# A fused Mamba scan and mixture-of-experts layer on one core: shifted ring rows, a table of PSUM banks, and delta finished in PSUM

## The chip, the cores and the metric

The kernel runs on one core of a Trainium2 chip. The metric is the device time of one execution in microseconds (us). The core has TensorE (PE, its weight loads shown apart as PEld), VectorE (DVE), ScalarE (ACT), GpSimd (POOL) and SyncE (SP), which here only starts DMAs. Each takes its own instructions in order; they wait for each other through semaphores.

## What is computed

```python
x = x + mamba(layernorm(x))           # x: 2 x 4096 x 256
x = x + ffn(layernorm(x))

# mamba: D_INNER 512, D_STATE 16, two branches with the same u and z
x, z = split(hidden @ in_proj_w.T)
u = silu(causal_conv1d(x, conv_w) + conv_b)                 # 4 taps
dt, B, C = split(u @ x_proj_w.T)      # per branch
delta = softplus(dt @ dt_proj_w.T + dt_bias)
h = exp(delta * A) * h + delta * u * B                      # scan over time
y = sum_n(h * C) + D * u
out = ((y1 - y2) * silu(z)) @ out_proj_w.T

# ffn: 8 experts, hidden width 512; every expert is computed, the two best are weighted
t = rmsnorm(x)
for e in range(8):
    acc += combine[:, e] * (gelu(t @ W1[e].T + b1[e]) @ W2[e].T + b2[e])
```

## The kernel before

**Tiling.** The 8192 tokens are worked on in 16 chunks (`NCH`) of 512 tokens (`T`), the two sequences in turn. A chunk's scan has 512 channels x 2 branches x 16 states = 128 tiles (`TILES`) of 128 partitions x 512 columns; a tile holds 32 channels x 4 states. Four tiles make a unit, so a chunk has 32 units (`UNITS`), and the loop over the units of a chunk is written out in every engine's program. Beside the scan of chunk c the same loop carries the convolution and projections of chunk c+1 and the experts of chunk c-1 (units 0 to 7) and c (units 8 to 31), four units to an expert: two with first-layer matmuls (`w1`), two with the second layer (`w2`).

**One unit of the scan.** The ring `ring` (line 188) holds `RING` = 5 units of four rows. DVE (units 0, 3, 4, 7, ...: `ON_DVE`) or GpSimd (the others) writes delta\*u\*B into the four rows (`b_product`, lines 785 and 994). ScalarE computes exp(delta\*A) into one of three PSUM banks (`decay`, line 634), at most three tiles ahead of the scan. DVE scans each row in place (`scans`, line 796). ScalarE saves the last column of each row as the start of that sequence's next chunk (`keep_last`, line 627: one copy for each pair of rows, between the decays). GpSimd then multiplies the rows in place by C (`c_product`, line 1006: two products of two rows), each after the wait for that pair's `keep_last` (semaphore `carried`, line 1015). TensorE sums the products over states into `ybank` two units later (`nsum`, line 403), and DVE gates the sum every eighth unit (`gated`, line 812).

**Delta.** For each of the eight groups of a chunk (quarter q of the channels, branch br) TensorE computes dt in unit `DT_AT` (2, 4, 10, 13, 16, 22, 26, 30). ScalarE takes |dt|, exp, ln into `dd` (`dt_act`, line 617), and DVE, at the end of the following unit, adds max(dt, 0) and multiplies by u, both results in SBUF (`dt_dve`, line 776). SyncE spreads `dd` over the partitions of `rep` with 16 DMAs (`spread_group`).

**PSUM banks.** Four banks (`bank0` to `bank3`) serve all other matmuls. `place_uses` (line 126) gives the 91 uses of a chunk to the banks in turn, in the order in which TensorE comes to them (`unit_uses`, line 88). A use may start when the use before it in the same bank was read out (`wait_free`, line 269).

**Order.** Nothing is scheduled by a program: each engine's order is written by hand in its loop over units (PE from line 505, ACT 703, DVE 942, POOL 1066, SP 1149). ScalarE's table for exp and ln is swapped out and in around each GELU (`ffn_act`, lines 660 and 661), once in four units. In the second half of a unit's loop body ScalarE reads what TensorE made in that unit (`ffn_act`, `x_act`, `dt_act`), and only then comes to the fourth decay of the next unit.

## Time and profile before

| | |
|---|---|
| device time, three runs | 4926.19, 4928.4, 4928.5 us (median 4928.4) |
| the profiled execution | 4928.08 us |
| its span | 4926.2 us (1.9 us lie outside) |
| busy share PE, DVE, ACT, POOL | 78, 82, 63, 76% |
| TensorE clock granted, mean | 0.889 of full |
| 16 chunks | 290 us each, about 46 us ahead and 230 us behind them |

The profile page gives busy time by engine and the costliest groups of instructions by source line. The timeline and the windows show one stretch of time. In each such row the number in brackets is the time for which the engine stood idle before the instruction, with the engine and line that ended the wait.

### The profile page before, as it was taken

To read this page: it belongs to the slowest core of one execution; us is meant where nothing else is said; L and a number is where in the kernel's file an instruction comes from. 1 tells how busy PE (TensorE), PEld (TensorE's weight loads), DVE (VectorE), ACT (ScalarE), POOL (GpSimd) and SP (SyncE) were. 2 spreads that over 40 slices of the span, in tenths; PEclk is the share of its full clock that TensorE was granted. 3 is DMA by queue.
4 is the path that set the end of the run, shared out by engine and by line. 5 is a ranking of instruction groups with operands and counts; after the bars stand their busy time and mean duration, and the time that the engine had idled before them with its cause. 6 is when DMAs were issued, how large, how long until landed. Compare 5 with 4: busy or idle time off the path is not lost. (4 is left out here: it accounts for less than half of the span.)

```text
span 4926.2 us, 55458 instructions
## 1 busy us (share of the span) xinstructions
PE 3861.6 (78%) x13450; PEld 1892.9 (38%) x13450; DVE 4030.0 (82%) x4160; ACT 3105.2 (63%) x5192; POOL 3719.9 (76%) x1644
## 2 busy tenths in 40 slices
PE   4787877777788777878877887787878878787877
PEld 2334333433434333343433334343333434333344
DVE  5798888979888887988889798888879888897910
ACT  3676666667666666766666676666667666666733
POOL 3697787969778786977879697787868778796810
PEclk7898998989889888989989898898989889898979
DMA  4353353535344353534435353443535344353511
GB/s 129 88 129 97 100 125 91 130 89 127 97 104 121 95 124 88 129 97 108 119 90 129 89 131 93 106 119 94 128 90 129 91 108 119 90 135 90 127 41 51
DMA packets 210633, 521.89 MB, mean 106 GB/s; under 512 B 45914, under 2 KB 73186, under 8 KB 210116
## 3 DMA queue, kind: packets, MB, share of 16 engines
q1 hardware_dynamic: 210244, 517.63, 41.3%
q8 instruction: 131, 2.15, 0.2%
q14 instruction: 258, 2.11, 0.1%
HBM read 235.26 MB, written 11.67 MB: 50 GB/s over the span
## 5 line engine op out<-in xcount | busy, mean ns | idle before, releaser
L1017 POOL TENSOR_TENSOR ring<-ring,BC 128x1024 f32<-128x1024 f32 x1024 | 2437.4, 2402 | 885.1 <-ACT h L632 883.9
L809 DVE TENSOR_TENSOR_SCAN ring<-dA,h,ring 128x512 f32<-128x512 f32 x2048 | 2482.3, 1262 | 444.6 <-ACT dA L645 443.7
L645 ACT ACTIVATE dA<-rep,Asc 128x512 f32<-128x512 f32 x2051 | 1392.0, 685 | 655.9 <-DVE ring L809 630.0
L436 PE MATMUL bank<-tT,w1b 128*128 128x512 f32 x2208 | 1205.2, 695 | 431.0 <-DVE acc L837 243.6
L445 PE MATMUL bank<-w2b,g 128*128 128x256 f32 x4288 | 1098.0, 414 | 220.1 <-ACT g L660 119.4
L1003 POOL TENSOR_TENSOR ring<-rep,BC 128x2048 f32<-128x2048 f32 x257 | 1178.6, 4586 | 54.7 <-DMA rep<-dd 54.7
L445 PEld LDWEIGHTS bank<-w2b,g 128*128 128x128 f32 x4288 | 876.6, 209 | 539.6 <-issue 288.6
L436 PEld LDWEIGHTS bank<-tT,w1b 128*128 128x128 f32 x2208 | 465.5, 222 | 1147.0 <-issue 900.3
L411 PE MATMUL ybank<-ring,sel 128*32 128x512 f32 x4096 | 651.5, 650 | 215.4 <-DVE zs L818 130.2
L655 ACT ACTIVATE g<-bank,b 128x512 f32<-128x512 f32 x536 | 352.4, 678 | 478.6 <-PE bank L436 478.6
L792 DVE TENSOR_TENSOR ring<-rep,bank 128x2048 f32<-128x2048 f32 x257 | 581.8, 2264 | 35.9 <-DMA rep<-dd 19.5
L837 DVE SCALAR_TENSOR_TENSOR acc<-bank,comb,acc 128x256 f32<-128x256 f32 x552 | 235.5, 467 | 207.6 <-PE bank L445 207.6
L632 ACT COPY h<-ring 128x2 f32<-128x2 f32 x1024 | 193.1, 189 | 253.3 <-DVE ring L809 244.2
L421 PE MATMUL bank<-dbl,bsel 32*128 32x512 f32 x514 | 305.6, 675 | 52.1 <-DVE acc L886 52.1
L411 PEld LDWEIGHTS ybank<-ring,sel 128*32 128x32 f32 x4096 | 94.2, 110 | 616.9 <-issue 356.8
L783 DVE TENSOR_TENSOR dd<-dd,u 128x512 f32<-128x512 f32 x130 | 289.6, 2228 | 4.5
L660 ACT ACTIVATE g<-g 128x2048 f32<-128x2048 f32 x134 | 256.0, 1910 | 1.5
L770 DVE SCALAR_TENSOR_TENSOR bank<-xpad,convw,bank 128x512 f32<-128x512 f32 x136 | 101.4, 745 | 150.9 <-ACT bank L593 148.3
L660 ACT ACT_TABLE_LOAD x138 | 177.1, 1283 | 6.4
L623 ACT ACTIVATE dd<-bank 128x512 f32<-128x512 f32 x130 | 77.3, 594 | 162.7 <-PE bank L400 162.7
L661 ACT ACT_TABLE_LOAD x138 | 177.1, 1283 | 2.5
L400 PE MATMUL bank<-dbl,dtw 32*128 32x512 f32 x260 | 144.6, 639 | 37.4 <-DVE acc L837 36.6
(116 smaller groups left out, 2323.8 us busy)
## 6 DMA issues: line engine op xcount, KB each, us to landing
rep<-dd SPq DMA_DIRECT2D x2064, 128.0 KB, 2.3
w1b<-in_w SPq DMA_DIRECT2D x138, 512.0 KB, 3.6
w2b<-in_w SPq DMA_DIRECT2D x138, 512.0 KB, 3.5
BC<-bc_rows SPq DMA_DIRECT2D x268, 256.0 KB, 7.4
xln<-in_x SPq DMA_DIRECT2D x18, 512.0 KB, 5.3
out<-acc SPq DMA_DIRECT2D x18, 512.0 KB, 4.2
x<-in_x SPq DMA_DIRECT2D x17, 512.0 KB, 6.1
bc_rows<-dbl SPq DMA_DIRECT2D x17, 128.0 KB, 2.3
```

Source lines behind the costliest of these rows:

```text
L411: ins = pe.matmul(ybank[D32 * jj:D32 * (jj + 1), :], sel[:, br, :], ring[:, slot(pu, jj), :], start=(br == 0 and ng == 0), stop=(br == BR ...
L421: ph.full(pe.matmul(ph.tile(("bt", un))[:, :], bsel[rows, ng, :], dbl[rows, k, :], start=True, stop=True), ("bt", un))
L436: ins = pe.matmul(ps[:, :], w1b[:, k, tok(hb)], tT[:, k, :], start=(k == 0), stop=(k == KD - 1))
L445: ins = pe.matmul(ps[:, i * DM:(i + 1) * DM], g[:, hb, tok(tb)], w2b[:, hb * DM:(hb + 1) * DM], start=(hb == 0), stop=(hb == HB - 1))
L645: act.activation(dA[DA_BANK[i]][:, :], rep[:, un // UG % 2, jj, 0, :], ACT.Exp, scale=Asc[:, a:a + 1]).then_inc(dA_done, 1)
L655: ins = act.activation(g[:, hb, :], ph.tile(name)[:, :], ACT.Identity, bias=b1[:, e, hb:hb + 1])
L660: act.activation(g[:, :, :], g[:, :, :], ACT.Gelu).then_inc(g_done, 1)
L783: dve.tensor_tensor(dd[:, br, 1, :], delta, u[:, k, q, :], ALU.mult).then_inc(dt_done, 1)
L792: ins = dve.tensor_tensor(ring[:, slot(pu, 0):slot(pu, 0) + N4, :], rep[:, un // UG % 2, :, 1, :], brow_tile, ALU.mult)
L809: dve.tensor_tensor_scan(s, dA[DA_BANK[i]][:, :], s, h[:, k, i:i + 1], ALU.mult, ALU.add).then_inc(scan_done, 1)
L1003: pool.tensor_tensor(ring[:, slot(pu, 0):slot(pu, 0) + N4, :], rep[:, un // UG % 2, :, 1, :], row, ALU.mult).then_inc(b_pool, 1)
L1017: pool.tensor_tensor(s, s, row, ALU.mult).then_inc(hc_done, 1)
```

## The change

Five things are changed; the values computed are the same.

- A ring row has 513 columns. B products and scan states lie in columns 1 to 512 (`states`), C products are written to columns 0 to 511 (`products`), which TensorE reads. Column 512 keeps the last state. `c_product` no longer waits for `carried`; whoever writes new B products into the slot waits for it instead (`ring_free`). `keep_last` is one copy of four columns after the four decays.
- The banks of the loop come from `place_loop`: each use goes to the bank that has the earliest expected release, by a table of guesses in units (`freed_about`).
- Delta is finished in the PSUM bank: DVE writes max(dt, 0) + ln(...) back into the bank, multiplies from there by u into `dd`, and ScalarE copies delta from the bank to `dd` in the next unit (`delta_act`), which frees the bank. DVE's step stands between the second and the third scan of a unit instead of at the unit's end. SyncE waits for ScalarE's copy.
- The residual additions (`out_dve`) are taken out of `ln2_dve`: one in unit 3 and one in unit 4, each after two scans, instead of both in unit 4.
- The two comparisons that mark the chosen experts are one instruction of 64 columns. Several waits for buffers are merged to one per bank.

```diff
@@
+def freed_about(un, name):
+
+    return {"bt": un + 1.3, "out": un + 1.9, "w2": un + 2, "b2": un + 2, "x": un + 1.7, "dt": un + 2.2,
+            "lg": un + 1.3}.get(name[0], un + 1.2)
+
+
+def place_loop():
+
+    free = [0.0] * NBANK
+    for _ in range(2):
+        count, place = [0] * NBANK, {}
+        for un in range(UNITS):
+            for name in unit_uses(un):
+                b = min(range(NBANK), key=lambda n: free[n])
+                place[name] = (b, count[b])
+                count[b] += 1
+                free[b] = freed_about(un, name)
+        free = [t - UNITS for t in free]
+    return place, count
...
-        ring = sb("ring", [P, RING * NG, T])
+        ring = sb("ring", [P, RING * NG, T + 1])
...
             eng.wait_ge(nsum_done, NSUM0 + UNITS * 2 * c + last + 1)
+            eng.wait_ge(carried, KEPT0 + 1 + UNITS * 2 * c + last + 1)
...
+        def states(un, jj, n=1):
+
+            return ring[:, slot(un, jj):slot(un, jj) + n, 1:T + 1]
+
+        def products(un, jj, n=1):
+
+            return ring[:, slot(un, jj):slot(un, jj) + n, 0:T]
...
+            def delta_act(n, q, br, ph):
+
+                act.wait_ge(du_done, BR * (n + q) + br + 1)
+                ph.free(act.copy(dd[:, br, 0, :], ph.tile(("dt", q, br))[:, :]), ("dt", q, br))
...
-                act.wait_ge(scan_done, SCAN0 + NG * (2 * UNITS * cc + pu) + 2 * (half + 1))
-                s0, first = slot(pu, 2 * half), NG * un + 2 * half
-                act.copy(h[:, k, first:first + 2], ring[:, s0:s0 + 2, T - 1]).then_inc(carried, 1)
+                act.wait_ge(scan_done, SCAN0 + NG * (2 * UNITS * cc + pu + 1))
+                act.copy(h[:, k, NG * un:NG * (un + 1)],
+                         states(pu, 0, NG)[:, :, T - 1]).then_inc(carried, 1)
...
-                        keep_last(cc, pu, 0)
-                        decay(nxt, NG * nun, DBANKS - 1)
-                        keep_last(cc, pu, 1)
-                        decay(nxt, NG * nun + DBANKS - 1, 1)
+                        decay(nxt, NG * nun, DBANKS)
+                        keep_last(cc, pu)
+                        if un - 1 in DT_AT:
+                            q, br = DT_AT[un - 1]
+                            delta_act(NB * (c if q else c + 1), q, br, ph)
...
                 dve.wait_ge(sp_ln, BR * (n + q) + br + 1)
-                ins = dve.scalar_tensor_tensor(delta, ph.tile(("dt", q, br))[:, :], 0.0, delta, ALU.max, ALU.add)
-                ph.free(ins, ("dt", q, br))
-                ph.wait_freed(dve, ("dt", q, br))
-                dve.tensor_tensor(dd[:, br, 1, :], delta, u[:, k, q, :], ALU.mult).then_inc(dt_done, 1)
+                v = ph.tile(("dt", q, br))[:, :]
+                chain.link(dve.scalar_tensor_tensor(v, v, 0.0, delta, ALU.max, ALU.add))
+                dve.tensor_tensor(dd[:, br, 1, :], v, u[:, k, q, :], ALU.mult).then_inc(du_done, 1)
...
-                for k in range(2):
-                    ins = dve.tensor_tensor(eq[:, k, :, :], iota[:, :].unsqueeze(1).to_broadcast([P, TB, E]),
-                                            i8[:, :, k].unsqueeze(2).to_broadcast([P, TB, E]), ALU.is_equal)
-                ins.then_inc(top_done, 1)
+                dve.tensor_tensor(eq[:, :, :, :], iota[:, :].unsqueeze(1).unsqueeze(1).to_broadcast([P, 2, TB, E]),
+                                  i8[:, :, 0:2].rearrange("p t k -> p k t").unsqueeze(3).to_broadcast(
+                                      [P, 2, TB, E]), ALU.is_equal).then_inc(top_done, 1)
...
                         scans(cc, pu, (0, 1), ph)
+                        if un - 1 in OUT_AT:
+                            out_dve(c, OUT_AT.index(un - 1), ph)
                         if un == LN2_AT:
                             ln2_dve(c, ph, chain)
                         if un - 1 in X_AT:
                             conv_dve(c + 1, 1 - k, X_AT.index(un - 1), ph, chain)
+                        if un - 1 in DT_AT:
+                            q, br = DT_AT[un - 1]
+                            dt_dve(NB * (c if q else c + 1), q, br, k if q else 1 - k, ph, chain)
                         scans(cc, pu, (2, 3), ph)
...
-                    pool.wait_ge(carried, KEPT0 + 2 * (2 * UNITS * cc + pu) + half + 1)
-                    s = ring[:, slot(pu, 2 * half):slot(pu, 2 * half) + 2, :]
-                    pool.tensor_tensor(s, s, row, ALU.mult).then_inc(hc_done, 1)
+                    pool.tensor_tensor(products(pu, 2 * half, 2), states(pu, 2 * half, 2), row,
+                                       ALU.mult).then_inc(hc_done, 1)
```

**Where instructions stand.** DVE in units 3 and 4, before: the last two scans of unit 3, the second-layer sum of the expert into `acc`, delta (`dd`), two scans of unit 4, then both residual additions (`x2`).

```order
L809 SCALAR_TENSOR_TENSOR ring<-dA0,h,ring 128x512
L279 ISA
L834 ISA
L837 SCALAR_TENSOR_TENSOR acc<-bank3,comb,acc 128x256
L283 ISA
L837 SCALAR_TENSOR_TENSOR acc<-bank3,comb,acc 128x256
L779 ISA
L780 SCALAR_TENSOR_TENSOR dd<-bank0,dd 128x512
L283 REGISTER_ALU
L783 TENSOR_TENSOR dd<-dd,u 128x512
```

The same place after: the first two scans of unit 3, one residual addition, delta in `bank3`, and only then the third scan.

```order
L845 SCALAR_TENSOR_TENSOR ring<-dA1,h,ring 128x512
L880 REGISTER_ALU
L298 REGISTER_ALU
L883 TENSOR_TENSOR x2<-x2,bank0 128x512
L816 ISA
L818 SCALAR_TENSOR_TENSOR bank3<-bank3,dd 128x512
L342 REGISTER_ALU
L819 TENSOR_TENSOR dd<-bank3,u 128x512
L844 REGISTER_ALU
L845 SCALAR_TENSOR_TENSOR ring<-dA2,h,ring 128x512
```

Delta moved ahead of two scans and of the expert's sum, and the first residual addition moved a unit forward.

TensorE in units 12 and 13, before: the biases of the second layer (`b2`), the first layer of expert 1 (`w1b`), the B row (`bsel`), the sum over states, the other half of the first layer.

```order
L489 MATMUL bank0<-b2,x2 128x256 x2
L489 MATMUL bank1<-b2,x2 128x256 x2
L434 ISA
L436 MATMUL bank2<-tT,w1b 128x512 x2
L275 REGISTER_ALU
L436 MATMUL bank3<-tT,w1b 128x512 x2
L275 REGISTER_ALU
L421 MATMUL bank0<-dbl,bsel 128x512
```

The same after:

```order
L519 MATMUL bank0<-b2,x2 128x256 x2
L294 REGISTER_ALU
L519 MATMUL bank3<-b2,x2 128x256 x2
L464 ISA
L466 MATMUL bank2<-tT,w1b 128x512 x2
L294 REGISTER_ALU
L466 MATMUL bank1<-tT,w1b 128x512 x2
L294 REGISTER_ALU
L451 MATMUL bank1<-dbl,bsel 128x512
```

The order is the same; the first `w1b` pair now follows the convolution's bank instead of the one that the expert's sum frees at the end of unit 12, and the B row follows a `w1b` use that ScalarE reads out, instead of a `b2` use that DVE reads out at the end of unit 13.

ScalarE in one unit (20, then the `w1` copy), before:

```order
L645 ACTIVATE dA2<-rep,Asc 128x512
L630 ISA
L632 COPY h<-ring 128x2
L644 REGISTER_ALU
L645 ACTIVATE dA0<-rep,Asc 128x512
L644 REGISTER_ALU
L645 ACTIVATE dA1<-rep,Asc 128x512
L630 REGISTER_ALU
L632 COPY h<-ring 128x2
L644 REGISTER_ALU
L645 ACTIVATE dA2<-rep,Asc 128x512
```

and after:

```order
L679 ACTIVATE dA2<-rep,Asc 128x512
L678 REGISTER_ALU
L679 ACTIVATE dA0<-rep,Asc 128x512
L678 REGISTER_ALU
L679 ACTIVATE dA1<-rep,Asc 128x512
L678 REGISTER_ALU
L679 ACTIVATE dA2<-rep,Asc 128x512
L664 ISA
L665 COPY h<-ring 128x4
L689 ACTIVATE g<-bank1,b1 128x512
```

The two small copies became one, behind the last decay.

## Rows read from the trace of the kernel before

**Rows 1.** The page's span and part 1: busy time by engine.

```profile
span 4926.2 us, 55458 instructions
PE 3861.6 (78%) x13450; PEld 1892.9 (38%) x13450; DVE 4030.0 (82%) x4160; ACT 3105.2 (63%) x5192; POOL 3719.9 (76%) x1644
```

**Rows 2.** Windows of one chunk: us, busy time by engine, clock, DMA.

```profile
2393.00:2577.00 184.00, 142.09 (x509) 72.39 (x509) 152.29 (x166) 120.34 (x203) 133.40 (x66) 0.87 0.33 86
2577.00:2683.00 106.00, 89.36 (x304) 39.78 (x303) 98.97 (x93) 70.28 (x122) 100.80 (x38) 0.92 0.61 150
```

**Rows 3.** Groups of instructions: busy us, mean ns | idle before, releasers.

```profile
L809 DVE TENSOR_TENSOR_SCAN ring<-dA,h,ring 128x512 f32<-128x512 f32 x2048 | 2482.3, 1262 | 444.6 <-ACT dA L645 443.7 <-DVE ring L792 0.3 <-issue 0.2
L1017 POOL TENSOR_TENSOR ring<-ring,BC 128x1024 f32<-128x1024 f32 x1024 | 2437.4, 2402 | 885.1 <-ACT h L632 883.9
L1003 POOL TENSOR_TENSOR ring<-rep,BC 128x2048 f32<-128x2048 f32 x257 | 1178.6, 4586 | 54.7 <-DMA rep<-dd 54.7
...
L783 DVE TENSOR_TENSOR dd<-dd,u 128x512 f32<-128x512 f32 x130 | 289.6, 2228 | 4.5
...
L632 ACT COPY h<-ring 128x2 f32<-128x2 f32 x1024 | 193.1, 189 | 253.3 <-DVE ring L809 244.2
...
L770 DVE SCALAR_TENSOR_TENSOR bank<-xpad,convw,bank 128x512 f32<-128x512 f32 x136 | 101.4, 745 | 150.9 <-ACT bank L593 148.3
...
L780 DVE SCALAR_TENSOR_TENSOR dd<-bank,dd 128x512 f32<-128x512 f32 x130 | 87.7, 674 | 12.8 <-ACT dd L625 12.8
...
L815 DVE SCALAR_TENSOR_TENSOR ybank<-u,dskip,ybank 128x512 f32<-128x512 f32 x65 | 48.4, 744 | 3.4 <-PE ybank L411 3.4
...
L818 DVE TENSOR_TENSOR zs<-ybank,zs 128x512 f32<-128x512 f32 x65 | 44.9, 691 | 2.2
...
L604 ACT COPY zs<-bank 128x512 f32<-128x512 f32 x64 | 35.5, 579 | 71.2 <-PE bank L383 71.2
```

**Rows 4.** Lines 783 and 874: count, shortest/median/longest in ns.

```profile
L783 DVE TENSOR_TENSOR dd<-dd,u x130: 692/2594/2697, 51.1 to 4683.8; 128x512 f32<-128x512 f32 x130
...
L874 DVE TENSOR_TENSOR eq<-iota,i x34: 181/2398/2782, 155.3 to 4748.8; 128x32 f32<-128x32 f32 x34
```

**Rows 5.** DVE's timeline in that chunk: start, us, instruction [idle before].

```profile
2413.47 1.28 DVE L809 TENSOR_TENSOR_SCAN ring<-dA,h,ring 128x512 f32<-128x512 f32 x1 [3.31 <-ACT dA L645]
...
2438.63 1.28 DVE L809 TENSOR_TENSOR_SCAN ring<-dA,h,ring 128x512 f32<-128x512 f32 x1 [7.14 <-ACT dA L645]
...
2484.88 1.28 DVE L809 TENSOR_TENSOR_SCAN ring<-dA,h,ring 128x512 f32<-128x512 f32 x1 [4.97 <-ACT dA L645]
...
2512.50 1.28 DVE L809 TENSOR_TENSOR_SCAN ring<-dA,h,ring 128x512 f32<-128x512 f32 x1 [4.16 <-ACT dA L645]
...
2529.78 1.55 DVE L770 SCALAR_TENSOR_TENSOR bank<-xpad,convw,bank 128x512 f32<-128x512 f32 x2 [8.60 <-ACT bank L593]
```

**Rows 6.** TensorE's timeline in that chunk: where a bank was not free.

```profile
2421.83 5.12 PE L445 MATMUL bank<-w2b,g 128*128 128x256 f32 x16 [6.29 <-DVE x L848]
...
2475.04 3.78 PE L436 MATMUL bank<-tT,w1b 128*128 128x512 f32 x4 [7.20 <-DVE ring L792]
...
2504.94 6.22 PE L436 MATMUL bank<-tT,w1b 128*128 128x512 f32 x8 [6.03 <-DVE acc L837]
2514.41 2.07 PE L421 MATMUL bank<-dbl,bsel 32*128 32x512 f32 x2 [3.26 <-DVE acc L886]
```

**Rows 7.** ScalarE's timeline: the copies of units 9 and 13, and a GELU.

```profile
2474.62 0.69 ACT L655 ACTIVATE g<-bank,b 128x512 f32<-128x512 f32 x1
...
2521.28 0.69 ACT L655 ACTIVATE g<-bank,b 128x512 f32<-128x512 f32 x1 [6.68 <-PE bank L436]
...
2523.70 1.28 ACT L660 ACT_TABLE_LOAD   x1
2524.99 1.91 ACT L660 ACTIVATE g<-g 128x2048 f32<-128x2048 f32 x1
2526.92 1.28 ACT L661 ACT_TABLE_LOAD   x1
```

77 lines of the change are left out of this document (39 added, 38 removed).

## The prediction

> **What bounds the kernel now.** I read the busy times first. VectorE is busy for 4030 of 4926 us, GpSimd for 3720, TensorE for 3862 [rows 1]: no engine is full, three are close. The windows of one chunk split this. In its first 184 us VectorE is busy for 152, so it idles for 32 us, and GpSimd idles for 51. In the last 106 us VectorE is busy for 99 and GpSimd for 101 [rows 2]: there both are nearly full. Then I read what VectorE waits for. The scans wait 444 us in all for ScalarE's decays, the convolution 148 us for ScalarE [rows 3]: together 37 us in each of 16 chunks. Five of these waits, all in the first part, make up 28.2 us of one chunk [rows 5]. In each ScalarE is not short of time: it stands in its own order behind a result of TensorE (6.68 us before the copy at 2521 [rows 7]) and then has a GELU with two table loads, 1.28 + 1.91 + 1.28 = 4.5 us, ahead of the decay or the convolution that VectorE needs. TensorE in turn is late because a PSUM bank was still full: 6.29, 7.20, 6.03 and 3.26 us in that chunk, 22.8 us [rows 6]. So the loop is VectorE's own work plus a ring of waits VectorE, bank, TensorE, ScalarE, VectorE. GpSimd's 884 us behind ScalarE's copies of the last column [rows 3] are mostly a symptom: those copies stand in ScalarE's order behind the same late work.
>
> **Delta.** The two instructions last 0.674 and 2.228 us [rows 3]. The multiply has both inputs in SBUF; its shortest case is 0.692 us, its median 2.594 [rows 4]. It can do the same work in 0.69 us, so the other 1.5 to 1.9 us is waiting inside the instruction. VectorE's other 512-column operations have an input in PSUM and show no such time: 0.691 for the same operation out of `ybank`, 0.744 to 0.745 for a three-input one that writes PSUM [rows 3]. GpSimd is what runs beside it nearly always, and I take its products, which last 2.4 us, as what is waited for. The new pair is of the forms of lines 815 and 818: 0.744 + 0.691 = 1.435 instead of 2.902 us. Saved: 1.47 us x 8 = 11.7 us a chunk, all VectorE's own time. Bounds of the saving: 0 if the wait has another cause that stays; 12.5 us if the first instruction keeps its 0.674.
>
> The Trainium skill (VectorE: DVE Perf Modes, section on the TRN2 errata) speaks against this edit: it charges a VectorE instruction that reads PSUM 62 cycles at 0.96 GHz more than one that reads SBUF, 65 ns, so the 128 multiplies of the loop would give back 8 us. The trace does not agree: 691 ns out of PSUM against 692 for the shortest out of SBUF [rows 3, 4].
>
> ScalarE's new copy is of the form of line 604, 0.579 us, 8 a chunk: 4.6 us. The merged last-column copy takes away 32 of 64 copies of 0.189 us, 6.0 us [rows 3]. ScalarE's work stays as it was, and its decays of the next unit no longer stand behind a small copy. The extra copy stands behind `keep_last` at a unit's end, where the decays are already out. Where a GELU follows at once (unit 5) it delays that by 0.6 us. That delta reaches `dd` later than before is hidden: the group that it feeds is used four units later or more, over 30 us, against 16 DMAs issued in about 10 us.
>
> **Delta's new place.** Before, delta came behind the fourth scan and the expert's sum; now it comes ahead of the third scan and waits there for ScalarE's ln. The fourth scan's decay stands right behind that ln in ScalarE's order, 0.69 us later. Where ScalarE is late, the wait used to be after three scans, now it is after two: a scan of 1.26 us of cover is lost, 0.69 is won: 0.6 us more wait. Where ScalarE is early, nothing. Behind the waiting instruction stand two scans, and behind them ScalarE's next decays and GpSimd's second product. I count 0.6 in units 3 and 5 (below) and 1 us for the other six together.
>
> **The comparisons.** Two instructions at a median of 2.398 us, shortest 0.181 [rows 4], become one. It still has both inputs in SBUF, so it still waits once: 2.4 us a chunk saved. Bounds: 0 (the one waits twice as long) and 4.6.
>
> **Banks and the earlier residual addition.** Here I follow the five waits [rows 5] one by one.
> - Unit 3, 3.31 us. TensorE has no bank wait here. It becomes a wait for ln, 3.3 + 0.6 = 3.9.
> - Unit 5, 7.14 us. TensorE waited 6.29 us [rows 6] for the bank that both residual additions of unit 4 released. The first is now in unit 3, before TensorE is there. 7.14 - 6.29 = 0.9, plus 0.6 for delta's place. The table also puts dt of unit 4 into the bank of the `w1` result just before it, which ScalarE has to copy first: 0.7 us for the copy and about as much for the way, 1.5. Together 3.0. VectorE then comes to unit 6 earlier than ScalarE has done its GELU: a new wait of 1.5 us.
> - Unit 10, 4.97 us. TensorE waited 7.20 us for VectorE to read a B row. The table puts this `w1` use behind the previous `w1` use, which ScalarE copies at 2474.62 and has done by 2475.3 [rows 7], while TensorE went on at 2475.04 [rows 6]. No gain: the wait has only another name. 5.0 stays.
> - Unit 13, 4.16 us. The first `w1` pair now follows the convolution's bank, free before two scans (2.5) and the sum (0.8) instead of after them: 3.3 us earlier, 0.9 is left.
> - Unit 14, 8.60 us. The 3.26 us before the B row goes, since ScalarE reads out its new predecessor: 5.3 is left. `w1` itself may still wait for the bias addition of unit 13.
> Before 28.2 us, after 3.9 + 3.0 + 1.5 + 5.0 + 0.9 + 5.3 = 19.6: 8.6 us a chunk. Bounds: 0, since four banks are in use all the time in either table, and about 20 if the ends of TensorE's waits (22.8 us) reach VectorE in full.
>
> **GpSimd's wait for `carried`.** The first product of a unit may start up to two decays and a copy earlier. GpSimd is not what VectorE waits for, so this is worth only what TensorE gets at a chunk's end, where it sums the last two units without its lag of two: the way through ScalarE's copy, about 1 us. In the second part, where GpSimd is at 101 of 106 us [rows 2], it keeps GpSimd from becoming the bound: VectorE saves 1.5 us in each delta there, and GpSimd loses as much idle time.
>
> **Shifted rows.** No row shows GpSimd or TensorE on them. VectorE reads `xpad` at columns 0, 1 and 2 and takes 745 ns where an unshifted operand takes 744 [rows 3]; this is the nearest row and I take 0. The other end: GpSimd's two forms differ by 5% an element (2402 ns for 1024 columns, 4586 for 2048 [rows 3]); 5% more on 64 products is 7.7 us of GpSimd a chunk, of which perhaps 3 would show.
>
> **Sum.** 11.7 + 2.4 + 8.6 + 1.0 - 1.0 = 22.7 us a chunk, 363 us for 16. Ahead of and behind the chunks the two first deltas and the last comparison give some 5 us. The profiled execution took 4928.08 us, its span 4926.2 and 1.9 outside it; the median of the runs is 4928.4, the same within 0.3. 4928 - 368 = 4560 us. A chunk then takes 267 us, VectorE busy for 237 of them.
>
> **Rivals.**
> - *The ring of waits closes again.* VectorE comes sooner, ScalarE and TensorE don't, so the waits grow by what the banks gave: 11.7 + 2.4 - 2 = 12 us a chunk, 4735 us. For it: unit 10, where the bank only changes its name; four banks with three uses in each unit. Against it: TensorE is busy for 231 of 290 us [rows 2], some of it at a low clock after waits.
> - *The waits nearly vanish*: 20 + 14 = 34 us a chunk, 4380 us. For it: TensorE's 22.8 us.
> - *Delta still waits for GpSimd*, in the new form too: 8.6 us a chunk alone is left, 4790 us. Against it: lines 815 and 818.
> - *Slower: GpSimd on shifted rows.* It is busy for 234 us of a chunk [rows 2], 154 of them in 64 products. If a product that reads and writes at an odd column took longer, GpSimd would be the bound once its chunk passes 285 us: 51 us over 64 products, 0.8 us each, 3.2 instead of 2.4 us. At 3.6 us (half as much again) a chunk takes 311 us plus a few: 5300 us. Nothing in the trace speaks for it; nothing on GpSimd itself excludes it.
>
> The Trainium skill (GPSIMD Engine Reference, Performance pitfalls for Q7 kernels) has a charge of that size, half as much again, for SBUF reads whose step is over 8 bytes, and names 8 bytes as what is fetched at once. The step here stays at 4 bytes, so by the rule as it stands the shift costs nothing; no row here shows either.
>
> **How the numbers follow.** Forecast 0.70 (4480 to 4650 on its own); waits close again 0.12; they vanish 0.08; delta still waits 0.02; something between the first two rivals and no change 0.02; slower 0.06. The range 4430 to 4740 takes in the forecast, the first rival and a part of the second. A difference of 0.2% (10 us) is about what a measurement of this kernel can tell from none. Faster 0.92, same 0.02, slower 0.06.
>
> **What would show it.** Right: line 819 at 0.69 us and line 818 at 0.74; one comparison at about 2.4; GpSimd's products at 2.4 us and waiting for VectorE's scans by name, not for ScalarE; in the first part of a chunk VectorE's waits at units 5, 13 and 14 clearly shorter, that at unit 10 as long as before; chunks of 267 us. Wrong: products above 2.5 us; a multiply above 1 us; VectorE waiting for ln (line 654) more than 8 us a chunk; waits for decays still at 28 us a chunk.

## The result, and the profile after

| | before | after |
|---|---|---|
| device time, median (runs) | 4928.45 us (4926.19 to 4929.94) | 4624.88 us (4622.89 to 4629.41) |
| ratio, 95% interval | | 0.9386 [0.9369, 0.9402] |
| span of the profiled execution | 4926.2 us | 4627.6 us |
| time between two comparisons of experts, middle chunks | 288.2 and 288.7 us in turn | 268.8 and 270.4 us in turn |

The change is faster by 304 us, 6.1%. The forecast was 4560 us, 65 us too low; the range 4430 to 4740 holds the time. A chunk lost 18.8 us where 22.7 were forecast. The 290 us from which the forecast counted is the longer of two kinds of chunk: between their first scans the chunks of before take 286.7 and 290.2 us in turn, those of after 268.2 and 271.1.

The page of after, span and busy time by engine, answers to [rows 1]:

```profile
span 4627.6 us, 54725 instructions
PE 3827.0 (83%) x13450; PEld 1883.7 (41%) x13450; DVE 3778.2 (82%) x4143; ACT 3111.0 (67%) x4810; POOL 3484.0 (75%) x1644
```

VectorE's work fell by 251.8 us, 15.7 a chunk, but its idle time only from 896 to 849 us: five sixths of the gain is work that went, one sixth is waiting. GpSimd's work fell by 236 us, which nothing in the forecast asked for.

The windows of one chunk of after, one of the longer kind as in [rows 2], cut at the same places of VectorE's order (us, then busy time of PE, PEld, DVE, ACT, POOL, clock, DMA share, GB/s):

```profile
2243.00:2413.30 170.30, 143.10 (x512) 71.29 (x511) 142.17 (x165) 120.29 (x188) 123.09 (x65) 0.90 0.37 96
2413.30:2512.50 99.20, 86.63 (x304) 39.51 (x302) 93.33 (x92) 70.19 (x112) 93.06 (x37) 0.95 0.62 153
```

The first part lost 13.7 us (10.1 of them work of VectorE), the second 6.8 us (5.6 work). VectorE still idles for 28.1 us of the first part: 3.6 us less than before, not 8.6.

The groups of instructions of after that answer to [rows 3] (busy us, mean ns | idle before, releasers):

```profile
L845 DVE TENSOR_TENSOR_SCAN ring<-dA,h,ring 128x512 f32<-128x512 f32 x2048 | 2490.8, 1266 | 276.9 <-ACT dA L679 262.4 <-issue 14.1 <-DVE ring L828 0.3
L1053 POOL TENSOR_TENSOR ring<-ring,BC 128x1024 f32<-128x1024 f32 x1024 | 2217.9, 2182 | 792.4 <-DVE ring L845 791.9
...
L1041 POOL TENSOR_TENSOR ring<-rep,BC 128x2048 f32<-128x2048 f32 x257 | 1164.6, 4532 | 83.2 <-DMA rep<-dd 55.6 <-PE ybank L441 27.6
...
L818 DVE SCALAR_TENSOR_TENSOR bank<-bank,dd 128x512 f32<-128x512 f32 x130 | 90.9, 699 | 194.8 <-ACT dd L654 193.2
...
L659 ACT COPY dd<-bank 128x512 f32<-128x512 f32 x130 | 74.9, 576 | 1.0 <-DVE dd L819 1.0
```

And the spread of the multiply and of the comparison (count, shortest/median/longest in ns), which answer to [rows 4]:

```profile
L819 DVE TENSOR_TENSOR dd<-bank,u x130: 691/691/693, 50.9 to 4381.7; 128x512 f32<-128x512 f32 x130
L909 DVE TENSOR_TENSOR eq<-iota,i x17: 224/1224/1237, 151.0 to 4444.6; 128x64 f32<-128x64 f32 x17
```

The scans wait 262 us for decays instead of 444, but the new first step of delta waits 193 us for ScalarE's ln, where its predecessor waited 13 [rows 3]. GpSimd waits for scans by name. Its product lasts 2182 ns instead of 2402.

VectorE's timeline in that chunk, the waits that stand where [rows 5] and the new ones of the forecast stood (start, us, instruction [idle before]):

```profile
2262.81 0.70 DVE L818 SCALAR_TENSOR_TENSOR bank<-bank,dd 128x512 f32<-128x512 f32 x1 [3.27 <-ACT dd L654]
2281.28 0.70 DVE L818 SCALAR_TENSOR_TENSOR bank<-bank,dd 128x512 f32<-128x512 f32 x1 [3.56 <-ACT dd L654]
2292.91 1.28 DVE L845 TENSOR_TENSOR_SCAN ring<-dA,h,ring 128x512 f32<-128x512 f32 x1 [2.11 <-ACT dA L679]
...
2315.18 1.28 DVE L845 TENSOR_TENSOR_SCAN ring<-dA,h,ring 128x512 f32<-128x512 f32 x1 [1.83 <-ACT dA L679]
...
2328.55 1.28 DVE L845 TENSOR_TENSOR_SCAN ring<-dA,h,ring 128x512 f32<-128x512 f32 x1 [4.97 <-ACT dA L679]
...
2344.31 1.55 DVE L807 SCALAR_TENSOR_TENSOR bank<-xpad,convw,bank 128x512 f32<-128x512 f32 x2 [2.89 <-ACT bank L623]
...
2354.78 1.28 DVE L845 TENSOR_TENSOR_SCAN ring<-dA,h,ring 128x512 f32<-128x512 f32 x1 [1.46 <-ACT dA L679]
...
2366.86 1.55 DVE L807 SCALAR_TENSOR_TENSOR bank<-xpad,convw,bank 128x512 f32<-128x512 f32 x2 [4.62 <-ACT bank L623]
```

These are units 3, 5, 6, 9, 10, 12, 13 and 14. The six that the forecast followed add up to 3.27 + 3.56 + 2.11 + 4.97 + 1.46 + 4.62 = 20.0 us, against its 19.6. Units 9 and 12 are waits that it did not have. Two of the six differ from chunk to chunk: in most chunks between these, unit 3 waits 4.6 us and unit 13 hardly at all; over the middle chunks the six are 19.9 us.

TensorE's timeline, with the waits that answer to the second, third and fourth line of [rows 6], and ScalarE's copies around the first, as in [rows 7]:

```profile
2319.01 3.47 PE L466 MATMUL bank<-tT,w1b 128*128 128x512 f32 x4 [5.03 <-ACT g L689]
...
2339.20 3.61 PE L405 MATMUL bank<-hnT,win 128*128 128x512 f32 x4 [2.81 <-DVE acc L873]
...
2346.78 6.66 PE L466 MATMUL bank<-tT,w1b 128*128 128x512 f32 x8 [1.06 <-DVE u L810]
2354.21 1.12 PE L451 MATMUL bank<-dbl,bsel 32*128 32x512 f32 x2 [0.78 <-ACT g L689]
```

```profile
2309.23 0.69 ACT L689 ACTIVATE g<-bank,b 128x512 f32<-128x512 f32 x1 [1.03 <-PE bank L466]
2318.27 0.69 ACT L689 ACTIVATE g<-bank,b 128x512 f32<-128x512 f32 x1
2322.52 0.69 ACT L689 ACTIVATE g<-bank,b 128x512 f32<-128x512 f32 x1 [3.56 <-PE bank L466]
```

As forecast, the bank wait at unit 9 has only another name: TensorE goes on at 2319.01, right behind ScalarE's copy at 2318.27. The `w1` pairs of unit 12 waited 6.03 us in before for the expert's sum and now wait 1.06 for the convolution. A part of the old wait, 2.81 us, stands further forward, before the convolution's matmuls (`win`), which waited for nothing there. The 3.26 us before the B row are 0.78.

### The profile page after: what moved, and what is told of

Read it like the earlier page. It is cut to its first block, busy times and chain, and to the rows that moved or that the text cites. A ratio compares the mean times of both kernels' runs of the same rounds, so it can differ in the third digit from the quotient of the medians.

```text
span 4627.6 us, 54725 instructions
## 1 busy us (share of the span) xinstructions
PE 3827.0 (83%) x13450; PEld 1883.7 (41%) x13450; DVE 3778.2 (82%) x4143; ACT 3111.0 (67%) x4810; POOL 3484.0 (75%) x1644
## 4 chain that ended last, share of the span: by engine, by line
PE 29%; issue 25%; DVE 21%; POOL 12%; ACT 10%; DMA 1%; DVEq 1%; SPq 1%; POOLq 0%; ACTq 0%
DVE ring L845 11%; PE bank L475 10%; PE bank L466 9%; POOL ring L1053 8%; POOL ring L1041 3%; PE ybank L441 3%; DVE acc L873 3%; DVE bank L807 2%; PE bank L487 2%; ACT g L694 2%; PE bank L430 2%; ACT g L689 1%; DVE ring L828 1%; PE bank L451 1%; DVE bank L818 1%
## 5 line engine op out<-in xcount | busy, mean ns | idle before, releaser
L1053 POOL TENSOR_TENSOR ring<-ring,BC 128x1024 f32<-128x1024 f32 x1024 | 2217.9, 2182 | 792.4 <-DVE ring L845 791.9
L845 DVE TENSOR_TENSOR_SCAN ring<-dA,h,ring 128x512 f32<-128x512 f32 x2048 | 2490.8, 1266 | 276.9 <-ACT dA L679 262.4
L679 ACT ACTIVATE dA<-rep,Asc 128x512 f32<-128x512 f32 x2051 | 1374.4, 686 | 794.5 <-DVE ring L845 752.3
L466 PE MATMUL bank<-tT,w1b 128*128 128x512 f32 x2208 | 1136.7, 658 | 213.2 <-ACT g L689 84.1
L1041 POOL TENSOR_TENSOR ring<-rep,BC 128x2048 f32<-128x2048 f32 x257 | 1164.6, 4532 | 83.2 <-DMA rep<-dd 55.6
L466 PEld LDWEIGHTS bank<-tT,w1b 128*128 128x128 f32 x2208 | 431.7, 207 | 888.6 <-issue 650.2
L441 PE MATMUL ybank<-ring,sel 128*32 128x512 f32 x4096 | 624.6, 654 | 151.2 <-DVE zs L854 115.9
L818 DVE SCALAR_TENSOR_TENSOR bank<-bank,dd 128x512 f32<-128x512 f32 x130 | 90.9, 699 | 194.8 <-ACT dd L654 193.2
L430 PE MATMUL bank<-dbl,dtw 32*128 32x512 f32 x260 | 158.5, 696 | 53.7 <-DVE u L810 40.5
L807 DVE SCALAR_TENSOR_TENSOR bank<-xpad,convw,bank 128x512 f32<-128x512 f32 x136 | 102.0, 750 | 118.8 <-ACT bank L623 116.4
L451 PEld LDWEIGHTS bank<-dbl,bsel 32*128 32x128 f32 x514 | 78.8, 191 | 280.5 <-issue 109.6
L405 PE MATMUL bank<-hnT,win 128*128 128x512 f32 x272 | 142.6, 652 | 57.6 <-DVE acc L873 34.1
```

The costliest lines, as they stand in the source:

```text
L441: ins = pe.matmul(ybank[D32 * jj:D32 * (jj + 1), :], sel[:, br, :], products(pu, jj)[:, 0, :], start=(br == 0 and ng == 0), stop=(br == BR ...
L451: ph.full(pe.matmul(ph.tile(("bt", un))[:, :], bsel[rows, ng, :], dbl[rows, k, :], start=True, stop=True), ("bt", un))
L466: ins = pe.matmul(ps[:, :], w1b[:, k, tok(hb)], tT[:, k, :], start=(k == 0), stop=(k == KD - 1))
L679: act.activation(dA[DA_BANK[i]][:, :], rep[:, un // UG % 2, jj, 0, :], ACT.Exp, scale=Asc[:, a:a + 1]).then_inc(dA_done, 1)
L845: dve.tensor_tensor_scan(s, dA[DA_BANK[i]][:, :], s, h[:, k, i:i + 1], ALU.mult, ALU.add).then_inc(scan_done, 1)
L1041: pool.tensor_tensor(states(pu, 0, N4), rep[:, un // UG % 2, :, 1, :], row, ALU.mult).then_inc(b_pool, 1)
```

## The experiments

All times are medians; a ratio is to the kernel before, whose median, measured again beside them, was 4928.1 to 4928.7 us. "Of after" means against 4624.9 us.

### The banks in turn

```diff
-    loop_place, loop_count = place_loop()
+    loop_place, loop_count = place_uses([n for un in range(UNITS) for n in unit_uses(un)])
```

> The changed kernel, with the loop's banks given in turn as before; everything else changed stays. If the table gave what the prediction took from it (3.3 us before the decay of unit 13 and 3.3 before the convolution of unit 14, while unit 5 is owed to the earlier residual addition), a chunk is 5 to 7 us longer: 4625 + 100 = 4725 us, and those two waits of VectorE are back at 3 to 4 and 8 us. If what matters is only that VectorE has less to do and the table changes names of waits, the time stays within 15 us of 4625.

4717.7 us, 0.9571 [0.9555, 0.9587]: 93 us more than after. Decays 317.0 us (262.4 in after), convolution 167.7 (116.4), ln 180.2 (193.2): together 93 us. The timelines of VectorE and of TensorE around unit 14 show what the table had taken away:

```profile
2431.70 1.54 DVE L807 SCALAR_TENSOR_TENSOR bank<-xpad,convw,bank 128x512 f32<-128x512 f32 x2 [8.57 <-ACT bank L623]
```

```profile
2406.94 6.16 PE L466 MATMUL bank<-tT,w1b 128*128 128x512 f32 x8 [4.19 <-DVE acc L873]
2416.36 2.07 PE L451 MATMUL bank<-dbl,bsel 32*128 32x512 f32 x2 [3.25 <-DVE acc L921]
```

8.57 us stand again where 8.60 stood before and 4.62 in after. The table is worth 93 us, seen mostly in units 13 and 14. At unit 5 it costs: the wait there is 2.7 us with the banks in turn and 3.56 with the table, the `w1` copy that dt now stands behind.

### Delta kept in SBUF

```diff
-                chain.link(dve.scalar_tensor_tensor(v, v, 0.0, delta, ALU.max, ALU.add))
-                dve.tensor_tensor(dd[:, br, 1, :], v, u[:, k, q, :], ALU.mult).then_inc(du_done, 1)
+                ph.free(dve.scalar_tensor_tensor(delta, v, 0.0, delta, ALU.max, ALU.add), ("dt", q, br))
+                ph.wait_freed(dve, ("dt", q, br))
+                dve.tensor_tensor(dd[:, br, 1, :], delta, u[:, k, q, :], ALU.mult).then_inc(du_done, 1)
```

ScalarE's copies `delta_act` go, SyncE waits for `du_done`; the place between the scans stays.

> The changed kernel with delta written to SBUF by VectorE again, both inputs of the multiply in SBUF, the bank freed by VectorE and no copy on ScalarE; its place between the second and third scan stays. If the multiply's length is a wait for GpSimd, it takes 0.69 us at least and about 2.2 to 2.6 in the median again, VectorE is busy for 150 to 200 us more and the time is 4625 + 160 = 4785 us (GpSimd loses 0.65 us for each as well). If the ring of bank waits is what bounds the loop, the longer multiply is taken up by shorter waits and the time rises by under 60 us.

4706.7 us, 0.9547 [0.9531, 0.9563]: 82 us more than after, half of what the theory wanted. VectorE is busy 117 us more. The multiply lasts 1.61 us in the mean, not 2.23. The timelines of VectorE and of GpSimd show what it waits for:

```profile
1166.37 3.91 DVE L815 TENSOR_TENSOR dd<-dd,u 128x512 f32<-128x512 f32 x1
```

```profile
1165.20 4.53 POOL L1037 TENSOR_TENSOR ring<-rep,BC 128x2048 f32<-128x2048 f32 x1 [3.70 <-PE ybank L441]
1169.69 2.62 POOL L1049 TENSOR_TENSOR ring<-ring,BC 128x1024 f32<-128x1024 f32 x1
```

It starts 1.2 us after a GpSimd instruction and ends at 1170.28, 0.55 us after that instruction's end at 1169.73. So it is throughout: 96 of the 130 multiplies start while a GpSimd instruction runs, and each of them ends 0.54 to 0.63 us after that instruction's end; the other 34 take 0.69 us each. So the pair in PSUM saves the rest of the GpSimd instruction that is running, and what that is depends on GpSimd's lengths and on the phase.

### Products in place, in the long rows

```diff
-            return ring[:, slot(un, jj):slot(un, jj) + n, 0:T]
+            return ring[:, slot(un, jj):slot(un, jj) + n, 1:T + 1]
```

`c_product` waits again for `carried`.

> The changed kernel with the C products written over the states in columns 1 to 512, so that each product waits for ScalarE's copy of the last columns, one copy a unit. Tells two things apart. (1) The products' length: 2.18 us in the changed kernel against 2.36 before. If that comes from writing one column lower than reading, it is 2.36 again here; if it comes from the rows' new length and start, it stays 2.18. (2) The wait for the copy: the prediction took it as worth 1 us a chunk. With the wait for all four scans back, the first product of a unit starts 2.5 us or more later, so GpSimd idles more. Expected: 4625 + 16 to 60 us; over 100 us more would say that GpSimd's place was worth much more than the prediction gave it.

4642.0 us, 0.9424 [0.9408, 0.944]: 17 us more, 1.1 us a chunk. The product takes 2183 ns here too, so what made it faster is not that it writes beside what it reads. The 17 us are not the price of GpSimd's wait alone: the comparison takes 3.99 us here instead of 1.22, 48 us of VectorE's time in all, and VectorE idles 28 us less (821 against 849).

### Products two columns lower

```diff
-        ring = sb("ring", [P, RING * NG, T + 1])
+        ring = sb("ring", [P, RING * NG, T + 2])
-            return ring[:, slot(un, jj):slot(un, jj) + n, 1:T + 1]
+            return ring[:, slot(un, jj):slot(un, jj) + n, 2:T + 2]
```

> The changed kernel with rows of 514 columns, states in columns 2 to 513 and products in 0 to 511: the products two columns lower instead of one, all rows starting at an even column. If any distance between where a product reads and where it writes makes it shorter, the products take 2.18 us again and the time is 4625 within 10 us. If the odd start matters, they change by some hundredths or by a tenth of a microsecond.

4624.8 us, 0.9386 [0.937, 0.9401], products 2182 ns: no difference between rows that start one and two columns in. The rival of a GpSimd slowed by shifted rows has nothing behind it.

### Delta after the third scan

```diff
-                        if un - 1 in DT_AT:
-                            ...
-                            dt_dve(NB * (c if q else c + 1), q, br, k if q else 1 - k, ph, chain)
-                        scans(cc, pu, (2, 3), ph)
+                        scans(cc, pu, (2,), ph)
+                        if un - 1 in DT_AT:
+                            ...
+                            dt_dve(NB * (c if q else c + 1), q, br, k if q else 1 - k, ph, chain)
+                        scans(cc, pu, (3,), ph)
```

> The changed kernel with delta on VectorE between the third and the fourth scan of a unit instead of between the second and the third. VectorE waited 193 us for ScalarE's ln (12.1 us a chunk). If the new place is what costs that, each wait gets shorter by up to one scan (1.26 us): all of the small ones (0.6 to 0.8 us) and 1.2 us of the large ones, together 7 to 9 us a chunk, and the time is 4625 - 110 = 4515 us, less what turns into later waits. If these waits are the old waits for decays under another name, that is if TensorE and ScalarE set the pace there, the time stays within 20 us of 4625.

4565.3 us, 0.9257 [0.9241, 0.9272]: 60 us less than after, for one scan that stands before delta instead of behind it. The waits for ln fall from 193 to 111 us, those for decays rise from 262 to 291:

```profile
L845 DVE TENSOR_TENSOR_SCAN ring<-dA,h,ring 128x512 f32<-128x512 f32 x2048 | 2494.6, 1266 | 313.4 <-ACT dA L679 291.1 <-issue 22.0 <-DVE ring L828 0.3
...
L818 DVE SCALAR_TENSOR_TENSOR bank<-bank,dd 128x512 f32<-128x512 f32 x130 | 89.3, 687 | 112.1 <-ACT dd L654 111.1
```

The size was over-expected, the sign and the place were right. The new place of delta, between the second and the third scan, costs 60 us against the place one scan later. TensorE's granted clock does not make the gain: it is 0.885 here and 0.902 in after.

### The convolution after the third scan too

```diff
-                        if un - 1 in X_AT:
-                            conv_dve(c + 1, 1 - k, X_AT.index(un - 1), ph, chain)
                         scans(cc, pu, (2,), ph)
+                        if un - 1 in X_AT:
+                            conv_dve(c + 1, 1 - k, X_AT.index(un - 1), ph, chain)
```

> As the run before, and the convolution too between the third and the fourth scan. VectorE waits 116 us for the convolution's input in the changed kernel, 1.2 to 2.9 us in unit 12 and 4.6 in unit 14 of each chunk. If a scan more of cover counts there, 2.4 us a chunk less than the run before, about 40 us. The rival: decays of the next unit come later, since two long steps stand behind the third scan, and nothing or less than 10 us is won.

4541.8 us, 0.9216 [0.9201, 0.9231]: another 24 us, of 40 expected. The waits for the convolution's input fall from 106.7 to 68.0 us, and those for decays rise from 291.1 to 305.1.

### Both residual additions in unit 4

```diff
-                        if un - 1 in OUT_AT:
-                            out_dve(c, OUT_AT.index(un - 1), ph)
                         if un == LN2_AT:
+                            for s in range(2):
+                                out_dve(c, s, ph)
```

> The changed kernel with both residual additions in unit 4 again, table of banks as changed. The prediction put 6.3 us of TensorE's waits in unit 3 down to them, of which 4.1 reach VectorE (7.1 us before the last scan of unit 5 against 3.6 plus 2.1 now, with delta's place in it). If so, a chunk is 3 to 5 us longer: 4625 + 65 = 4690 us, and TensorE again stands some 6 us before the second-layer matmuls of unit 3. If the table alone does it, no more than 10 us.

4761.2 us, 0.9661 [0.9645, 0.9677]: 136 us more than after, 8.5 a chunk, twice the theory. The waits for ln are 292.9 us, 100 more, and VectorE's timeline has this at unit 5, where after has 3.56:

```profile
2351.02 0.70 DVE L818 SCALAR_TENSOR_TENSOR bank<-bank,dd 128x512 f32<-128x512 f32 x1 [8.58 <-ACT dd L654]
```

5.0 us a chunk come from this wait, another 1.0 from the expert's sum in the same unit, about 1.0 from the ln of unit 11 and 0.7 from that of unit 3. TensorE stands 4.9 us before the second-layer matmuls of unit 3. Of the edits that were undone one at a time, the earlier residual addition is worth most.

### Two comparisons

```diff
-                dve.tensor_tensor(eq[:, :, :, :], ...
+                for k in range(2):
+                    ins = dve.tensor_tensor(eq[:, k, :, :], ...
```

> The changed kernel with the two comparisons of 32 columns apart again. One of 64 columns takes 1.22 us in the changed kernel; before, two took 2.4 us each. If each waits for the GpSimd instruction that is running, the second waits for a whole product (2.2 to 2.4 us) and VectorE is busy for 2.2 us a chunk more: 4625 + 35 = 4660 us. If they fall into a place where VectorE is early anyway (unit 9, where it waits 1.4 to 1.8 us for a decay right after), it is 5 to 15 us.

4633.9 us, 0.9407 [0.9391, 0.9422]: 9 us more, of 34 us more busy time (53.6 against 19.8 us). The intervals of this run and of after overlap, so the 9 us are hardly told from none. The wait of 1.4 to 1.8 us in unit 9 goes when the second comparison is back: VectorE then only came sooner to a decay that was not ready.

### The kernel before with long rows

```diff
-        ring = sb("ring", [P, RING * NG, T])
+        ring = sb("ring", [P, RING * NG, T + 1])
-                                    ring[:, slot(pu, jj), :], start=...
+                                    ring[:, slot(pu, jj), 0:T], start=...
```

The other four uses of the rows get `0:T` too; nothing else of the change is in it.

> The kernel before with one edit: the ring's rows have 513 columns, of which columns 0 to 511 are used for everything, products in place. Theory (a product of two rows is faster where a row is followed by an unused column, whatever is shifted): products fall from 2.36 to 2.18 us here too, 1024 x 0.18 = 184 us less work on GpSimd, but little in the end time, since DVE in the kernel before waits hardly at all for GpSimd: 4928 to 4908. Rival (the faster product comes from the missing wait for the state copies or from anything else in the new kernel): products stay at 2.36 us and the time at 4928. Second rival: GpSimd's products were on the path after all: 4880 or less.

4860.4 us, 0.9862 [0.9846, 0.9879]: 68 us less than before. The number is the second rival's (4880 or less), not the theory's 4908: GpSimd's products were on the path after all. The page and the groups say where (the profiled execution is the longest of its four, 4878.2 us with a span of 4876.4):

```profile
PE 3885.3 (80%) x13450; PEld 1926.7 (40%) x13450; DVE 3950.6 (81%) x4160; ACT 3099.9 (64%) x5192; POOL 3533.1 (72%) x1644
```

```profile
L1017 POOL TENSOR_TENSOR ring<-ring,BC 128x1024 f32<-128x1024 f32 x1024 | 2249.3, 2218 | 1011.3 <-ACT h L632 1010.1
...
L783 DVE TENSOR_TENSOR dd<-dd,u 128x512 f32<-128x512 f32 x130 | 218.1, 1678 | 4.5
```

The products fall to 2218 ns in the mean with one unused column, unshifted and in place. But the two products of a unit part ways, as GpSimd's timeline shows:

```profile
2401.10 2.35 POOL L1017 TENSOR_TENSOR ring<-ring,BC 128x1024 f32<-128x1024 f32 x1
2404.89 2.00 POOL L1017 TENSOR_TENSOR ring<-ring,BC 128x1024 f32<-128x1024 f32 x1 [1.44 <-ACT h L632]
```

Over all units the first product, of rows 0 and 1, has a median of 2353 ns, as in before (2357), and only the second, of rows 2 and 3, falls, from 2365 to 1998. With the states one column further on, in the run with products in place, both take 2.18 us (2184 and 2179). So the theory, an unused column behind each row, holds for half the products; the column in which the rows start counts too.

VectorE's idle time does not fall (926 us against 896): it never waited for GpSimd between instructions. What falls is its busy time, by 79 us, 71.5 of them in the multiply of line 783 [rows 3], since that waits inside itself for the running GpSimd product: in before and here, 128 of the 130 multiplies start beside a GpSimd instruction and end 0.54 to 0.55 us after it. So the shorter product reached the time through VectorE's busy time. This fits the run with delta in SBUF: in long rows the multiply costs 1.6 us and not 2.2, and there is less for PSUM to save.

### Delta at the unit's end

```diff
                             ffn_dve(f, un - 1, ph, last_ph=loop_phase(c - 1) if un - 1 < UE else None)
+                        if un - 1 in DT_AT:
+                            ...
+                            dt_dve(NB * (c if q else c + 1), q, br, k if q else 1 - k, ph, chain)
```

It is taken out between the scans, and `delta_act` goes from behind `keep_last` to the end of ScalarE's unit.

> The changed kernel with delta still finished in PSUM, but DVE's two instructions stand again at the end of the unit, behind the expert's accumulation, and ScalarE's copy of delta at the end of its unit. Theory (the 193 us for which DVE waits for ln are the price of the new place between the second and the third scan): the wait for ln falls to under 40 us; some of it comes back as waits for decays, since the bank is freed 4 us later and ScalarE's copy goes behind its other work: 4500 to 4560. Rival (the end of the unit is as bad, because B rows and the experts' banks wait for the later release): 4610 to 4680.

4687.8 us, 0.9519 [0.9503, 0.9535]: 63 us more than after. The theory's time falls; the rival's cause is seen, its range (to 4680) just missed. The ln waits are gone, but the scans wait for decays 471 us instead of 262, and TensorE for the bank:

```profile
L845 DVE TENSOR_TENSOR_SCAN ring<-dA,h,ring 128x512 f32<-128x512 f32 x2048 | 2494.9, 1266 | 495.3 <-ACT dA L679 471.4 <-issue 19.3 <-DVE ring L828 0.3
...
L451 PE MATMUL bank<-dbl,bsel 32*128 32x512 f32 x514 | 325.3, 716 | 158.7 <-ACT dd L659 102.4 <-DVE acc L873 31.4 <-ACT g L689 24.9
...
L818 DVE SCALAR_TENSOR_TENSOR bank<-bank,dd 128x512 f32<-128x512 f32 x130 | 88.8, 683 | 12.0 <-ACT dd L654 12.0
```

TensorE's matmuls for B rows wait 102 us for ScalarE's copy of delta (39 in after). VectorE's new waits stand in units 7 and 9, 2.5 and 6.0 us in the mean of the middle chunks, against none and 1.7 in after. Finishing delta in the bank makes the bank's release part of the ring of waits, so delta may not be late. TensorE's granted clock is lower here, 0.877 against 0.902, and its busy time 56 us longer; how much of the 63 us is due to that, and what lowered it, is not shown.

### The SiLU of z in unit 7

```diff
-ZSILU_AT = 8
+ZSILU_AT = 7
```

On top of the kernel with delta and convolution after the third scan.

> The kernel with delta and convolution after the third scan (4541.8), and ScalarE's SiLU of z with its two table loads (4.5 us in one piece) moved from unit 8 to unit 7, away from the copies and the GELU of unit 9. Theory (DVE's waits of 1.4 us in unit 9 and 5.3 us in unit 10 are one delay, made by ScalarE reaching the expert's copies late, for which TensorE waits 5.0 us): unit 9's wait goes and unit 10's falls to about 2: 4.5 us a chunk, 4470. Rival (unit 10's wait is the GELU with its table loads, 5 us, wherever the SiLU stands): only unit 9's wait goes, or goes to unit 8: 4520 to 4542.

4529.3 us, 0.9187 [0.9171, 0.9202]: 12 us less than the 4541.8 without it, by intervals that just touch. The wait of unit 9 goes, that of unit 10 falls from 5.3 us to 3.7 to 4.7 in all chunks but one, not to 2, and unit 8 gets a new one of 2.96. The rival stands in the main: ScalarE's SiLU of z and its GELU, each with its table loads, are both waited for where they stand.

### Delta after the fourth scan

```diff
-                        if un - 1 in DT_AT:
-                            ...
                         scans(cc, pu, (3,), ph)
+                        if un - 1 in DT_AT:
+                            ...
```

On top of the last one, with ScalarE's copy where it was.

> The kernel of the SiLU in unit 7 (4529.3; its waits for ln are 111.5 us) with delta moved by one more scan, behind the fourth, but still ahead of the expert's accumulation and with ScalarE's copy of it where it was. Theory (DVE at the third place still comes too early for ln in three of the eight groups; the later the better as long as ScalarE is not kept waiting): the wait for ln falls to under 20 us, decays rise by less: 4470 to 4500. Rival (the loss in the run with delta at the unit's end came from ScalarE, whose copy of delta waited 53 us for DVE and kept the bank and the next decays): ScalarE's copy now waits 1.4 us in each of 128 groups right after the copy of the states, ahead of its other work, and what ln loses the decays take: 4530 to 4580.

4523.6 us, 0.9179 [0.9164, 0.9194]: the intervals of this and of the kernel it starts from overlap. The waits have moved:

```profile
L845 DVE TENSOR_TENSOR_SCAN ring<-dA,h,ring 128x512 f32<-128x512 f32 x2048 | 2491.3, 1266 | 417.3 <-ACT dA L679 393.9 <-issue 19.3 <-DVE ring L828 0.3
...
L818 DVE SCALAR_TENSOR_TENSOR bank<-bank,dd 128x512 f32<-128x512 f32 x130 | 87.6, 674 | 13.0 <-ACT dd L654 13.0
...
L659 ACT COPY dd<-bank 128x512 f32<-128x512 f32 x130 | 75.9, 584 | 57.7 <-DVE dd L819 57.7
```

Ln falls from 111.5 to 13.0 us and decays rise from 306.4 to 393.9. What ln loses the decays take, as the rival had it, but the time lies outside both ranges (4470 to 4500, 4530 to 4580): ScalarE's copy waits 57.7 us in all, 0.4 a group and not 1.4. It waited 53 in the run with delta at the unit's end. That wait therefore is not what made that run slow: there the bank waits behind line 659 are 102 us for the B rows, here 18. This fits the later release, from behind the expert's sum and the end of ScalarE's unit; which of these two counts was not taken apart. This version and the one before it beat before and after by about 400 and 100 us.

## Why the prediction was right, and where it was wrong

**What bounds the kernel: right.** No engine is full in after either (83, 82, 67, 75%), and edits that do no less work but move a release or a place in an order moved the time: the banks 93 us, the residual addition 136, delta's place 60. Only the last move, delta behind the fourth scan, shifted waits and not the time. The sentence "GpSimd is not what VectorE waits for" holds for VectorE's idle time alone: GpSimd's products stood inside VectorE's busy time, and longer ring rows, which shorten them, are worth 68 us in the kernel before.

**Delta: right in its own row, but another edit shares it.** The multiply is at 691 ns out of PSUM and the first step at 699, where 744 was taken from a row that adds and multiplies out of the accumulating bank. The pair costs 180.8 us instead of 377.3: 12.3 us a chunk, forecast 11.7, inside the bounds 0 to 12.5. "I take its products as what is waited for" is shown by the ends of the multiplies, 0.54 to 0.55 us behind a product in 128 of the 130 of the kernel before, and by the long rows, which cut the multiply from 2.23 to 1.68 us without touching it. The time that PSUM gives, once rows are long, is 82 us.

**The comparisons: mis-sized, both ways.** That each waits once is right: all in the loops, in before and after, end 0.04 to 0.09 us after a GpSimd instruction. The one comparison takes 1.22 us in the median, not 2.4, since it now starts 3.4 us into a GpSimd instruction of 4.5. The busy time of the comparisons falls from 81.7 to 19.8 us, the shorter products included: 3.6 us for each of 17. But only 9 us in all, 0.6 a chunk and hardly clear of noise, reach the end time beside the other edits, since the wait of unit 9 takes the rest. The forecast had 2.4, and named no cover for it.

**Shifted rows: the missed term.** "This is the nearest row and I take 0": the range given there only knew dearer products. They became 0.22 us cheaper in the mean, 219.5 us of GpSimd's work; 0.18 us of it is in every product, the rest came from products that ran beside a multiply. The shift itself costs nothing, as its two runs show; the longer row gives 68 us in the kernel before. The forecast of "products at 2.4 us" was wrong and hid a gain, much of which it had booked as delta's.

**Banks and the earlier residual addition: right in sum.** Forecast 19.6 us left over six waits, measured 20.0. By unit: 3: 3.9 against 3.27; 5: 3.0 against 3.56; 6: 1.5 against 2.11; 10: 5.0 against 4.97; 13: 0.9 against 1.46; 14: 5.3 against 4.62. The one that "only changes its name" did. That the sums agree to 0.4 us is luck in part: three waits came out 0.6 us longer and two 0.6 to 0.7 shorter. But the two edits are worth 93 and 136 us when each is undone alone, far more than the 8.6 us a chunk, 138 us, put down for both. So their gains depend on each other, and parts measured by undoing one at a time add up to more than the whole; both were not undone together.

**Delta's new place: the step that failed.** The prediction counted 0.6 us in units 3 and 5 "and 1 us for the other six together". VectorE waits 193.2 us for ln, 12.7 of them ahead of the chunks as in before, so 11.3 a chunk; units 3 and 5 have 7.3 of these (forecast 6.9), the other six groups 3.9, not 1. For these six groups "Where ScalarE is early, nothing" was judged by where VectorE stood before; in after it comes to ln too early in 67 of the 96 groups, mostly by 0.6 to 1.7 us. The text itself named more than 8 us of ln a chunk as a sign that it is wrong, and it was. The missed term is 2.9 us a chunk, 46 us of the 65 by which the forecast was low. Moving delta by one scan returns 60 us, but a part of that comes from units 3 and 5, whose waits the forecast had. The placement at the unit's end, the place of before, is no cure (+63), so the best place lies between them.

**New waits that the forecast did not have.** Unit 9 waits 1.4 to 1.8 us for a decay and unit 12 1.2 to 2.9 us for the convolution: VectorE arrives earlier, ScalarE does not. Unit 18 waits 1.0 us for a decay in the same way. This is the mechanism of the first rival (4735 us) at a small scale. Against them stand waits that shrank and that the forecast did not follow, above all that for a decay in unit 1, from 3.5 to 1.7 us in the mean, and that for the expert's sum in unit 5, from 1.3 to none.

**The balance.** Against the forecast VectorE's work fell by 1.6 us more a chunk (15.7 against 14.1), and its waits by 5.7 us less (46.8 / 16 = 2.9 instead of 8.6). The difference is 4.1 us, 66 us in 16 chunks. 4560 + 66 = 4626, against 4625. The agreement to 1 us is chance: the sixteenths hold the 5 us that the forecast added for what lies outside the chunks, and the profiled execution is 4.5 us above the median.

**The rivals.** Waits that vanish, a delta that still waits for GpSimd and a GpSimd slowed by the shift are all out, the last by the run two columns lower and by the 2182 ns. **GpSimd's wait for `carried`** was put at 1.0 us a chunk; the run in place, where it is back, is 1.1 us a chunk longer, with the longer comparison in it.

The Trainium skill (VectorE: DVE Perf Modes, section on the TRN2 errata) would, by the estimate from its cycle counts, have delta's multiply dearer by 65 ns out of PSUM; it measures 691 ns in all 130, no more than the 692 of the shortest out of SBUF [rows 4]. The Trainium skill's rule for GpSimd's reads (GPSIMD Engine Reference, Performance pitfalls for Q7 kernels) charges a read only where its step is over 8 bytes; rows shifted by one and by two columns, with their step of 4 bytes, agree at 2182 ns each. The start of a row is another matter, as the long rows in the kernel before show with 2353 and 1998 ns.

## What to carry to other kernels

If a VectorE instruction with both inputs in SBUF is longer in the median than at its shortest, look whether it ends a fixed time after the GpSimd instruction beside it, as here after 0.55 us. Where it does, shorten that instruction or put one input in PSUM, and count the two remedies once. When a step that waits for ScalarE is moved ahead in VectorE's order, count the wait anew for every place it has, with the faster VectorE and not with the old one, and try it one instruction later. If its result stays in a bank, the order must not be so late that the bank's next use waits.

## What the runs showed of the hardware that was not expected

- A multiply with both inputs in SBUF that starts beside a GpSimd instruction ends 0.54 to 0.63 us after that instruction: 128 of 130 in before, 96 of 130 in the run with delta in SBUF, the others 0.69 us long. With one input in PSUM all 130 take 691 to 693 ns. The comparisons do the same with 0.04 to 0.09 us, in every run: 1.22 us in after, where they start 3.4 us into GpSimd's instruction, and 3.99 in the run with products in place, where they start 0.4 us into it.
- GpSimd pays as well, but not in the instruction that the multiply waits for. In before that one keeps its 2.36 us, and the product that comes next takes 2.81; in the run with delta in SBUF the next one takes 2.63 instead of 2.18.
- GpSimd's product of two ring rows takes 2361 ns in the median where rows of 512 columns touch. In longer rows it takes 2179 to 2184 where the states start in column 1 or 2, but 2353 for rows 0 and 1 and 1998 for rows 2 and 3 of a unit where they start in column 0. What runs beside it on VectorE makes no such difference: products beside scans and without them agree to 12 ns. Which property of the start counts was not taken apart.
